# TensorE's adding up of 258 supers, written out without its loop

## The edit

TensorE's loop over the 16 turns becomes 16 copies of its body. `m` is then a number, so that the values waited for and the addresses of the loads of table positions are constants. The two semaphores `s_hot_d` (VectorE's) and `s_hot_a` (ScalarE's) are replaced by one per one-hot buffer, which both makers raise: TensorE waits on it once per super, for twice the number of uses of the buffer, or for once the number where VectorE alone makes it. The load of the next four positions moves behind the second slot of its super, from behind the first. VectorE and ScalarE keep their loops.

```diff
-        s_hot_d = sem("s_hot_d")
-        s_hot_a = sem("s_hot_a")
+        s_hot = [sem(f"s_hot{k}") for k in range(HOT_BUFS)]
...
                     nc.scalar.activation(onehot[k % HOT_BUFS][:, ACT_SLOT, :], apart[n % 2][:, :], ACT.Relu, scale=-1.0,
-                                         bias=1.0).then_inc(s_hot_a, 1)
+                                         bias=1.0).then_inc(s_hot[k % HOT_BUFS], 1)
...
             def super_turn(m, count=BODY):
                 for k in range(count):
                     at = pe.snap(table_regs[k], min_val=0, max_val=(PAIR_BANKS - 1) * 1024 + (BANK_COLS - 1) * ROW)
-                    pe.wait_ge(s_hot_d, m * BODY + (k + 1))
-                    if k % ACT_OF != ACT_OF - 1:
-                        pe.wait_ge(s_hot_a, m * ACT_TURN + act_slots(k + 1))
+                    makers = 1 if k % ACT_OF == ACT_OF - 1 else 2
+                    pe.wait_ge(s_hot[k % HOT_BUFS], makers * ((m * BODY + k) // HOT_BUFS + 1))
...
-                        if r == 0 and k % PLACES_AT_ONCE == 2 and count == BODY:
+                        if r == 1 and k % PLACES_AT_ONCE == 2 and count == BODY:
                             following = k - 2 + PLACES_AT_ONCE
                             find_tables(following % BODY, m * BODY + following)
                     last.then_inc(s_added, 1)
 
             find_tables(0, 0)
-            with pe.Fori(0, SUP_TURNS) as m:
+            for m in range(SUP_TURNS):
                 super_turn(m)
...
-                    last.then_inc(s_hot_d, 1)
+                    last.then_inc(s_hot[k % HOT_BUFS], 1)
```

More of the change, by code:

```diff
@@ L101 @@
 ACT_OF = 4
+assert HOT_BUFS == ACT_OF and BODY % HOT_BUFS == 0
 ACT_TURN = BODY // ACT_OF * (ACT_OF - 1)
```

## What the kernel has to compute

```python
sums = jax.ops.segment_sum(edge_attr, src, num_segments=n)
counts = jax.ops.segment_sum(ones, src, num_segments=n)
edge_attr_agg = sums / jnp.maximum(counts, 1.0)[:, None]
combined = jnp.concatenate([x, edge_attr_agg, u_expanded], axis=1)
h = jax.nn.relu(combined @ W1 + b1)
x = layernorm(x + (h @ W2 + b2))
```

## Where the time went without the edit

| | |
|---|---|
| time, median of 3 | 794.07 us |
| the profiled execution | 792.66 us |
| its span | 790.9 us |
| TensorE matmul busy | 756.2 us (96%) |
| VectorE busy | 708.0 us (90%) |
| ScalarE busy | 549.0 us (69%) |
| matmuls of the supers (L948) | 6,192, from 452.0 to 663.0 us |
| L948's share of the chain that ended last | 26% |
| instruction fetches over the span | 18 packets, 0.29 MB on q8; 24 packets, 0.20 MB on q14 |

### Its profile

How to read it: one execution, slowest core, us unless ns; L and a number is a source line. 1 busy time by engine, 2 the same in 40 slices (tenths; PEclk the granted TensorE clock), 3 DMA queues, 4 the chain that set the end, 5 groups by cost and what they waited for, 6 DMA issues and landing times.

```text
span 790.9 us, 31568 instructions
## 1 busy us (share of the span) xinstructions
PE 756.2 (96%) x11398; PEld 717.1 (91%) x11399; DVE 708.0 (90%) x2317; ACT 549.0 (69%) x1128; POOL 410.8 (52%) x410
## 2 busy tenths in 40 slices
PE   8899999999999999999999889999999997999995
PEld 4699999999999999999999889999999997889995
DVE  8999999999999999999999178888888887899985
ACT  2366666666666676676676678778787873788876
POOL 4077777777677777776766600000000002788983
PEclk9999999999999999999999999999999998999998
DMA  6366656666666666666675588888888889512122
GB/s 217 127 213 201 208 203 206 212 204 222 221 210 210 223 202 203 209 216 227 206 207 173 177 273 255 247 255 250 251 251 254 251 249 230 140 53 66 54 66 65
DMA packets 74034, 156.37 MB, mean 198 GB/s; under 512 B 10851, under 2 KB 51044, under 8 KB 73239
## 3 DMA queue, kind: packets, MB, share of 16 engines
q1 hardware_dynamic: 57096, 102.33, 44.7%
q0 software_dynamic: 16896, 53.54, 18.0%
HBM read 95.47 MB, written 60.37 MB: 197 GB/s over the span
## 4 chain that ended last, share of the span: by engine, by line
PE 64%; DVE 26%; issue 4%; ACT 2%; POOL 1%; DMA 1%; ACTq 0%; DVEq 0%; SPq 0%; POOLq 0%
PE ps L948 26%; PE ps L868 21%; DVE perm L1162 10%; PE ps L795 7%; PE ps L1006 4%; DVE attr_buf L1078 3%; DVE attr_buf L1072 3%; DVE pre L1291 2%; DVE pos L1083 1%; POOL h_low L634 1%; DVE stats L1317 1%; DVE weights_z L1312 1%; PE ps L802 1%; PE ps L821 1%; ACT h_high L742 1%
## 5 line engine op out<-in xcount | busy, mean ns | idle before, releaser
L605 POOL DMA_INDIRECT sorted_rows<-payload,idx x264 | 298.0, 1129 | 137.7 <-ACT payload L655 54.4
L868 PE MATMUL ps<-attr_buf,perm 128*128 128x198 bf16 x3168 | 303.2, 253 | 1.1 <-ACT attr_buf L648 0.8
L868 PEld LDWEIGHTS ps<-attr_buf,perm 128*128 128x128 bf16 x3168 | 289.2, 96 | 6.2 <-ACT attr_buf L648 1.2
L655 ACT CAST payload<-ps 128x792 bf16<-128x792 f32 x264 | 217.8, 825 | 76.5 <-PE ps L868 64.8
L1162 DVE TENSOR_SCALAR perm<-place_of,pos 128x512 bf16<-128x512 int16 x792 | 241.8, 364 | 2.4 <-PE ps L868 1.7
L1252 DVE TENSOR_SCALAR onehot<-node_of,sup 128x256 bf16<-128x256 int16 x838 | 183.1, 282 | 42.8 <-PE ps L948 20.1
L948 PE MATMUL ps<-sup,onehot 128*128 128x64 bf16 (+1 forms) x6192 | 205.0, 193 | 7.7 <-issue 1.8
L948 PEld LDWEIGHTS ps<-sup,onehot 128*128 128x128 bf16 x6192 | 197.3, 98 | 15.5 <-issue 12.0
L625 POOL TENSOR_TENSOR xs<-xs,b_all 125x256 f32<-125x256 f32 x50 | 38.1, 786 | 213.0 <-DMA xs<-in_x 213.0
L723 ACT ACTIVATE apart<-node_of,sup 128x256 bf16<-128x256 int16 x194 | 97.1, 501 | 38.4 <-PE ps L948 37.1
L795 PE MATMUL ps<-xt,w1x 128*128 128x125 f32 x800 | 100.5, 279 | 4.2 <-DVE pos L1083 1.6
(11 more groups left out here) (150 smaller groups left out, 606.4 us busy)
## 6 DMA issues: line engine op xcount, KB each, us to landing
sup<-sorted_rows SPq DMA_DIRECT2D x129, 396.0 KB, 4.0
attr_buf<-in_edge_attr SPq DMA_DIRECT2D x43, 576.0 KB, 4.5
xs<-in_x SPq DMA_DIRECT2D x5, 1120.0 KB
out<-weights_z SPq DMA_DIRECT2D x25, 224.0 KB
x_stage<-in_x SPq DMA_DIRECT2D x47, 112.0 KB
sorted_rows<-payload,idx POOLq DMA_INDIRECT x264, 2.8
pre<-jump_d SPq DMA_DIRECT2D x1, 1560.0 KB, 10.8
pre<-first_d SPq DMA_DIRECT2D x1, 780.0 KB, 7.6
```

The lines of the kernel that those rows point to most:

```text
L605: pool.indirect_dma_start(out=sorted_rows, out_offset=bass.IndirectOffsetOnAxis(ap=idx[:, n:n + 1], axis=0), in_=payload[s][:, :], in_offs ...
L655: nc.scalar.copy(payload[s][:, :].rearrange("p (r w) -> p r w", w=PART), slots_p[s % PSUM_BUFS]).then_inc(s_pay, 1)
L868: last = nc.tensor.matmul(slot_p[s % PSUM_BUFS][r].rearrange("p (h f) -> p h f", f=PLANE), places, parts(a, t * CB + s), start=(t == 0 and ...
```

## Forecast, written ahead of the run

TensorE was taken as the bound while the supers are added up; 794.1 - 2.9 (address arithmetic) - 3.2 (loop turns) + 2 (instruction pages) = 790 us, range 785.5 to 810 us.

## Measured

Run time went up by 5.9%.

The changed kernel takes 841.65 us (median of 8 runs, 837.04 to 842.41) against 794.06 us before (8 runs, 792.92 to 796.13). The ratio is 1.0588, 95% interval 1.0567 to 1.0609: slower by about 47.6 us. The profiled execution of after has a span of 836.2 us.

The account below looks back on a forecast made before the run.

Parts of the forecast that it names:

- TensorE bounds the stage, and all that it loses or wins shows in the end: Adding up of the supers, 452 to 663 us: TensorE is the bound, the chain runs through it from end to end.
- Written out, the code needs a page every 4 to 5 us, some 50 in all: TensorE's instructions while adding up the supers: 16 KB pages fetched every 4 to 5 us, some 50, instead of once.
- Most of the pages are hidden; 2 us for all of them: Instruction fetches while adding up the supers: the second old fetch cost no visible stall, so 2 us charged for all pages.
- the other side: Instructions arrive too late: 50 pages at 0.4 us cost 20 us against 6 won, 808 us; slower by over 0.2%: chance 0.40.
- A late page costs the time that TensorE stands: Adding up of the supers: a late page was priced as a TensorE stall, 0.4 us for each of 50 pages.
- The gain is at most 6 us: Adding up of the supers: 2.9 us from address arithmetic ahead of 64 loads plus 3.2 us from 16 loop turns.
- the 46 ns of arithmetic ahead of the load: TensorE's sequencer, before each load of four table addresses: the address arithmetic goes, 64 x 0.046 = 2.9 us; the load stays.
- The turn of the loop with its register waits costs 0.2 us: TensorE's loop over supers: one stretch of 96 matmuls in four takes 3.31 instead of 3.11 us; 16 turns give 3.2 us.

## Afterwards

### Why the prediction was wrong

I forecast 790 us, in a range of 785.5 to 810 us, most likely a small gain; measured were 841.65 us against 794.06 us before, 5.9% slower. **The main cause is the fetching of TensorE's instructions.** Without its loop the stage is 51 pages of 16 KB, each used once. A page's matmuls take 3.87 us and the next page is ready only later than that, so TensorE stood idle after every 120 matmuls: 46.0 us of stops in the chain that ended last, against 4.8 us in the kernel before. With only the loop put back, the rest of the change kept, the kernel took 778.46 us, so writing out alone costs about 62 us, and the other parts give about 15 us back. And with a loop body of two turns, about 105 KB, the first pass, which fetched its pages, had such stops, while the seven later passes ran the same code without fetching it and without a stop (781.57 us).

Step by step:

- *TensorE bounds the stage, and all that it loses or wins shows in the end.* Right. With the loads of supers cut to an eighth, the kernel before still took 794.43 us; and with the loop put back the stage was 14.3 us shorter than before (196.7 against 211.0 us), the kernel about 15 us.
- *Written out, the code needs a page every 4 to 5 us, some 50 in all.* Right: 51 packets in 254.3 us, one in 5.0 us, or in 4.7 us without the long stops at the end.
- *Most of the pages are hidden; 2 us for all of them.* This is the step that failed. I took it from the first pass of the old loop, where the second of two fetches caused no visible stop. But that TensorE was slowed by the gaps around its register load: 96 matmuls in about 3.2 us are 120 in 4.0 us. Two fetches could not show a margin, and the margin is below zero: in the changed kernel with the loads of supers cut to an eighth and the DMA engines nearly idle (share 0.15), the restarts on two pages were still 4.2 us apart on average, of which the page's matmuls filled 3.87 us: 1.8 us until the next page's packet began, 1.05 us of packet, 1.4 us from its end to the restart. That is a stop of 0.33 us. Where pages and full loads shared the engines, the packet began after 2.2 us and a stop was 0.80 us on average. I had named late pages as the other side and given them 0.4 us each, 20 us in all and a time of 808 us. The mechanism was that one; a stop was twice as long, and with what hangs on a stop the pages cost about 62 us, not 20.
- *A late page costs the time that TensorE stands.* It costs more. The profile lets a matmul last 193 ns while one starts every 31 ns, so about 0.16 us of each stop is hidden under the last matmul's bar: 50 x 0.16 = 8 us. And the clock: after the stop of 2.28 us it averaged 0.81 of full speed and 240 matmuls took 1.2 us longer; after the stops of 4.58 and 2.96 us it averaged 0.60 and 0.71 and cost 2.1 and 1.2 us. Together: in the profiled executions, 838.09 and 779.15 us, the stage of the changed kernel is 57.6 us longer than with the loop put back (254.3 against 196.7 us). Of this the stops in the chain are 46.0 - 2.8 = 43.2 us (from 456 us on) and the hidden ends about 8 us. The clock is about 5 us: 4.5 us behind the three long stops and 1.7 us in the first 9.2 us, at 0.82, less 1.4 us behind the one long stop of the other kernel. That is about 56 us in all. Why the stage began at a lower clock is not shown.
- *The gain is at most 6 us.* Mis-sized by more than a factor of two. With the loop kept, the new semaphores and the new place of the load gained about 15 us; the place alone gained about 9 us and the semaphores alone about 8 us. Bars of 3.11 us with 0.09 us between them looked like a loss of 0.09 us. The honest measure was the rate: with both parts 96 matmuls take 96 x 30.9 = 2.97 us, so that a period of 3.2 us loses 0.23 us, and one of 3.4 us 0.43 us. I counted only the 46 ns of arithmetic ahead of the load, and the load itself, 331 ns, did not change. What changed is that no gap recurs with it any more: it is issued later in its super, and one wait per super stands in place of two. That the sequencer then keeps enough of a lead over TensorE would fit, but no run shows the lead itself. The gains of the two parts nearly add (9 and 8 us alone, 15 us together; 601 matmuls in 20 us before, 627 and 628 with one part, 653 with both).
- *The turn of the loop with its register waits costs 0.2 us.* Wrong. With the loop kept and both other parts in place, matmuls ran without a gap through the turns, at the same 30.9 ns (1,133 in 35.03 us, about three turns) as inside a written-out page ((3.87 - 0.16) / 120 us). The 0.2 us that recurred once per turn went with the new semaphores or the new place of the load, not with the loop; which of the two took it away is not shown.

The Trainium skill, "Runtime: NRT & Kernel Launch", section "Instruction fetch mechanics", says that TensorE's instruction store holds 128 KiB and is refilled in blocks of 16 KiB, and that passing such a border is mostly hidden. The sizes agree with this case: packets of 16 KB, and a body of about 105 KB (768 matmuls at 120 to a page) that was fetched once for eight passes. That the border is hidden does not agree: at this rate of instructions a border cost 0.80 us on average, and 0.33 us with the DMA engines nearly idle; the measurement decides.

The same section takes a branch back as a reason for written-out code, since it can force a fetch. Here the loop of about 50 KB fetched three pages in the whole stage and showed no stop at its turns.

What stays open: why a page's packet begins no sooner than 1.5 us after the page before it is entered, why 1.1 to 1.6 us pass between its end and the restart, and whether the loads of `xs`, begun after the stage, would spare the two longest stops. The first two can't be read from these traces, the third was not tried.

### What to carry to other kernels

Before a hot loop is written out, divide the time that its instructions keep the engine busy by the 16 KB pages that they fill: at two instructions per 31 ns a page lasts under 4 us, and here the next one took 4.2 us on average even with the DMA engines nearly idle; the loop, whose code was fetched once, was the faster form, and a body of about 105 KB was still fetched only once. Look for idle time "issue" that recurs after a fixed number of instructions rather than of work items, and for the packets of the instruction queue. Measure small gaps between pipelined matmuls by the rate over a whole period, never by the gap that is drawn, and test the parts of a change apart: this one held a gain of 15 us under a loss of 62.

### What the runs showed of the hardware

- A 16 KB instruction page took 0.88 to 1.9 us as a packet at a DMA share of 0.76, and 0.88 to 1.4 us at 0.15. TensorE restarted 1.1 to 1.6 us after its end at either share.
- The DMA share shows in when the packet begins: on average 2.2 us after the restart ahead of it at a share of 0.76, and 1.8 us at 0.15.
- Behind the large loads of `xs`, at a DMA share of 1.01, the packets began 5.6 and 6.2 us after the restart, and the wait for one page grew to 4.58 us, in the changed kernel; with small loads of supers it was 4.58 us too.
- A body of 768 matmuls with their weight loads, about 105 KB, ran seven passes after its first with one page fetched from 482 us on.
- A register load of 331 ns in TensorE's sequencer can cost TensorE nothing: in the loop with both other parts of the change, matmuls ran gapless for 77 us, with such a load after every 96.
- Stops of 2.28, 4.58 and 2.96 us were followed by mean granted clocks of 0.81, 0.60 and 0.71 in the stretches behind them.
